# The low halves of split weights, computed on GpSimd instead of VectorE, in a four-layer conditioned transformer

**Trace summary.** The page is one execution under the profiler, slowest core; times in us unless marked ns, Lnnn a source line. Parts: engine busy times, 40 slices in busy tenths (PEclk is TensorE's granted clock), DMA queues, the critical chain, the costliest instruction groups (busy, mean ns, idle before and its releaser), DMA issues.

```text
span 2254.0 us, 38957 instructions
## 1 busy us (share of the span) xinstructions
PE 2027.5 (90%) x15592; PEld 1496.4 (66%) x15592; DVE 1314.6 (58%) x2892; ACT 1143.8 (51%) x1705; POOL 245.4 (11%) x359
## 2 busy tenths in 40 slices
PE   6978899899989998999899889899888898999998
PEld 4346478658966994788375656788786556464658
DVE  4757637756773767476547572462445749483823
ACT  2344634573655456545726455553443464637363
POOL 2000001202100210112020000012010101010101
PEclk9687999899989999999889999999998998999999
DMA  5334332343333233333322312446254141314111
GB/s 160 70 110 76 95 101 71 78 112 87 89 77 106 72 88 79 94 97 87 98 66 27 111 12 61 67 86 126 37 92 130 7 123 24 100 14 108 14 12 25
DMA packets 204730, 173.97 MB, mean 77 GB/s; under 512 B 54822, under 2 KB 164678, under 8 KB 204550
## 3 DMA queue, kind: packets, MB, share of 16 engines
q1 hardware_dynamic: 197974, 158.76, 30.3%
q0 software_dynamic: 6576, 12.71, 2.1%
HBM read 125.57 MB, written 40.11 MB: 74 GB/s over the span
## 4 chain that ended last, share of the span: by engine, by line
PE 61%; DVE 19%; ACT 12%; issue 3%; DMA 3%; SPq 2%; POOL 1%; ACTq 0%; POOLq 0%; DVEq 0%
PE PSA L1843 15%; PE PSA L1858 12%; DVE MX L1493 8%; PE PSA L1747 6%; PE PSA L1634 5%; PE PSA L1724 4%; PE PSA L1737 4%; PE PSA L1694 4%; ACT PB L1342 4%; DVE FL L1393 2%; PE PSA L1706 2%; PE PSA L1657 2%; PE PSA L1767 1%; DVE HH L1613 1%; ACT FH L1372 1%
## 5 line engine op out<-in xcount | busy, mean ns | idle before, releaser
L1493 DVE TENSOR_REDUCE MX<-PSA 128x1 f32<-128x512 f32 x768 | 490.3, 682 | 309.2 <-PE PSA L1724 305.2
L1843 PE MATMUL PSA<-A,FH 128*128 128x256 f32 x2520 | 442.6, 291 | 13.5 <-DVE HH L1613 10.8
L1858 PE MATMUL PSA<-FH,HH 128*128 128x288 f32 x2016 | 440.4, 309 | 2.0 <-DVE HH L1613 2.0
L1379 ACT ACTIVATE HH<-PSA 128x512 fp32r<-128x512 f32 x252 | 150.5, 597 | 568.4 <-PE PSA L1843 562.4
L1342 ACT ACTIVATE PB<-PSA 128x1024 f32<-128x1024 f32 x384 | 370.6, 1024 | 104.0 <-PE PSA L1737 103.3
L1843 PEld LDWEIGHTS PSA<-A,FH 128*128 128x128 f32 x2520 | 362.2, 194 | 35.0 <-issue 17.2
L1858 PEld LDWEIGHTS PSA<-FH,HH 128*128 128x128 f32 x2016 | 324.1, 192 | 40.6 <-issue 36.4
L1858 PE MATMUL PSA<-FL,HH 128*128 128x288 f32 x1008 | 300.3, 298 | 0.0
L1252 POOL TENSOR_TENSOR X<-X,TM 128x288 f32<-128x288 f32 x176 | 139.1, 805 | 1466.1 <-DVE TM L1558 1466.0
L1724 PE MATMUL PSA<-KS,QS 54*128 54x512 f32 x768 | 226.4, 515 | 38.9 <-DVE MX L1493 13.3
L1747 PE MATMUL PSA<-PB,VT 128*32 128x512 f32 x1536 | 227.0, 657 | 0.0
(11 more groups left out here) (164 smaller groups left out, 2232.5 us busy)
## 6 DMA issues: line engine op xcount, KB each, us to landing
qkd<-HH SPq DMA_DIRECT2D x48, 504.0 KB
ST<-in_L_cond_w SPq DMA_DIRECT2D x51, 432.0 KB
ST<-in_L_cond_w SPq DMA_DIRECT2D x102, 192.0 KB
QS<-qkd SPq DMA_DIRECT2D x88, 144.0 KB
KS<-qkd SPq DMA_DIRECT2D x88, 144.0 KB
QS<-qkd SPq DMA_DIRECT2D x144, 72.0 KB
KS<-qkd SPq DMA_DIRECT2D x144, 72.0 KB
ST<-in_L_cond_w SPq DMA_DIRECT2D x153, 48.0 KB
```

The source lines that it names most:

```text
L1379: e.activation(r(HH[u][:, 0, :]), PS[bk][:, :], gelu)
L1493: e.reduce_max(MX[p // 2 % 2][:, col:col + 1], PS[bk][:, :], axis=AX.X).then_inc(free[bk], 1)
L1843: m = e.matmul(PS[bk][:, s_ * 256:(s_ + 1) * 256], r(w_), r(x_[:, half * 256:(half + 1) * 256]), start=(z == 0), stop=(z == 6))
L1858: m = e.matmul(PS[bk][:, 0:C], r(HH[u][:, c, tk]), r(w_), start=False, stop=(j == NCH - 1 and z == 2))
```

**Timings so far.**

| | us |
|---|---|
| median of 3 runs | 2263.48 (2255.86 to 2264.01) |
| profiled execution, its time | 2255.86 |
| its span | 2254.0 |
| TensorE busy | 2027.5 (90%) |
| VectorE busy | 1314.6 (58%) |
| ScalarE busy | 1143.8 (51%) |
| GpSimd busy | 245.4 (11%) |

**Task.**

```python
# x (4, 512, 288), cond (4, 288); four layers, 16 heads of 18, hidden size 1152
mod = silu(c) @ w_ada + b_ada                      # shift, scale, gate (twice)
h = modulate(layernorm(x), shift, scale)
qkv = h @ w_qkv + b_qkv
attn = softmax(q @ k.T * 18 ** -0.5); o = attn @ v
x = x + gate * (o @ w_proj + b_proj)
xn = modulate(layernorm(x), shift2, scale2)
# layer 0: 4 experts, top 2 of the gate logits; layers 1 to 3: one MLP
hmid = gelu(xn @ w1 + b1); y = hmid @ w2 + b2
x = x + gate2 * y
```

**Modification.** The subtraction that writes the low part of a split weight moves from VectorE's program, step "fix", to GpSimd's program, step "split". Its operands, its waits and the semaphore that it raises are the same. The three-part fix stays on VectorE.

```diff
@@ pool_program @@
+                elif kind == "split":
+                    key, k, _, m, _ = a
+                    hi, lo, s0, nh, nl, _ = split_of(key)
+                    w.wait_ge(s_whi, m + 1)
+                    e.tensor_tensor(r(lo), ST[k % 2][:, s0:s0 + nl], hi[:, 0:nl], ALU.subtract).then_inc(s_wlo, 1)
@@ dve_program @@
                 if kind == "fix":
                     key, k, m = a
-                    hi, lo, s0, _, nl, (f0, nf) = split_of(key)
+                    hi, _, s0, _, _, (f0, nf) = split_of(key)
                     w.wait_ge(s_whi, m + 1)
                     e.tensor_tensor(r(hi[64:R2 - 1, f0:f0 + nf]), ST[k % 2][64:R2 - 1, s0 + f0:s0 + f0 + nf],
                                     hi[64:R2 - 1, f0:f0 + nf], ALU.subtract).then_inc(s_wfix, 1)
-                    e.tensor_tensor(r(lo), ST[k % 2][:, s0:s0 + nl], hi[:, 0:nl], ALU.subtract).then_inc(s_wlo, 1)
```

**After the run.** The kernel now needs 0.52% more time.

| | before | after |
|---|---|---|
| median | 2263.48 us | 2275.94 us (2266.87 to 2282.1, 11 runs) |
| ratio to before | | 1.0052, 95% interval 1.0035 to 1.007 |
| span of the profiled execution | 2254.0 us | 2274.0 us |

The account below looks back on a forecast made before the run. The prediction took TensorE, busy 2027.5 of 2254.0 us, to bound the kernel. Gains of 11 and some 6 us less about 4 us made 13 us off 2263.5, so 2250 us, range 2222 to 2274.

Parts of the forecast that it names:

- 136 us of VectorE's work: VectorE's subtractions moved to GpSimd: 124.8 us for the low part FL and about 12 us for the other four weight tiles.
- GpSimd has the room; the subtraction takes 1.52 us there, 520 us busy in all: On GpSimd: 544-column subtraction 1.52 us, scaled from 805 ns for 288 columns; 171 cost 260 us; busy some 520 of 2254.
- The change takes 180 subtractions, 10% of its time, off VectorE: On VectorE, mostly in layer 0: 180 subtractions fewer, 10% of its 1314.6 us busy time.
- the sum: Effect on the whole kernel: 17 us won less 4 us lost, 13 us off 2263.5.
- Freed VectorE time is worth 17 us on TensorE's path: TensorE's waits: 11 us from FL in the chain, plus some 6 us of shorter waits for MX, HH and A.
- only a quarter was counted: FL carries 45 us of the chain; TensorE's own queue beside it is nearly as long, so 11 us counted.
- Late weights and late buffers cost 4 us: At the start, WQ and WV splits come 2 and 1 us later; staging buffer frees about a microsecond later when loads are late.
- The strongest way to the other side: GpSimd's in-order queue delays residual additions and stage loads: 0.15 us on 171 pieces, 26 us more, 2276; over 0.5% slower: 0.16.

**Why the prediction was wrong.**

**Main cause.** The prediction took 136 us of VectorE's work for free time once it stood on GpSimd. VectorE's small remaining subtraction, 33x128 with both inputs in SBUF, starts on the same semaphore as GpSimd's large one, and it stands still while GpSimd reads SBUF: 675 ns on average instead of 320, once 6.26 us beside five GpSimd subtractions in a row. VectorE's busy time fell by 41 us, not 136, and in those stalls the score maxima and the hidden tiles, for which TensorE waits, stood behind it: in one such place TensorE was idle for 3.45 us. With the whole low part on GpSimd but that small subtraction replaced by a write-only instruction, the kernel took 0.9927 of the kernel before; the changed kernel takes 1.0052. Being held therefore costs about 28 us. With all but 8 columns of the low part left out the kernel took 0.9841, 36 us less than before, so the rest, about 19 us, is put down to the low part's coming late from GpSimd. That 36 gained less 28 and 19 gives back the measured loss says nothing more, as the three are differences between the same four times. A kernel of its own bears out the size of the second: with GpSimd made to spend 1.3 us per piece on writing ahead of the 8 columns, it took 0.9902, 14 us more than without.

Point by point:

- *GpSimd has the room; the subtraction takes 1.52 us there, 520 us busy in all.* Right: 1.40 us and 504.3 us. Room was not the question.
- *The change takes 180 subtractions, 10% of its time, off VectorE.* Wrong: the failed step. VectorE was freed of 3%, as the sum had no term for what GpSimd's reading does to the two-input instructions that stay on VectorE. (The subtractions are 184, 2892 instructions less 2708; that alone changes little.) The kernel before had a sign of it: the same small subtraction took 289 ns as a rule and 2182 ns at worst, and the large one 725 and 1199, in a kernel where GpSimd read SBUF for 139 us for its residual additions. The means (320 and 730 ns) hid that.
- *Freed VectorE time is worth 17 us on TensorE's path.* Too small: with the low part cut to 8 columns the time fell by 36 us, of which about 6 can be the low part's being ready sooner (TensorE's wait for it went from 7.3 to 1.5 us). Of the 45 us that the low part's subtraction has in the chain of waits that ended last, only a quarter was counted; that was a guess. Nor does VectorE cause all of TensorE's idle time: for ScalarE's softmax tiles alone TensorE waited 27.5 us before. In that kernel TensorE's idle time (span less busy) is 210.0 us against 226.5 before, and its busy time is down by 18.6, at a granted clock of 0.942 against 0.937 over the span.
- *Late weights and late buffers cost 4 us.* Too small: 14 to 19 us by the two kernels above. TensorE's wait ahead of the matmuls on the low part doubled from 7.3 to 15.6 us. With both subtractions on GpSimd lateness was dearer still: that wait was 28.7 us, VectorE was at 1139.1 us busy with neither subtraction there to be held, and the kernel still took 1.0071.
- *The strongest way to the other side: GpSimd's order delays the residual additions and VectorE's gated terms (TM) behind them, 2276 us.* The number came out by luck, the mechanism did not: VectorE's waits for the residual additions ahead of TM stayed at 2.1 us (2.3 before), and ahead of the layer statistics went from 14.7 to 18.0. That is 3 us of VectorE's time; the loss came mainly from elsewhere.

The chip's rule behind it is one that the Trainium skill states, in "SBUF — State Buffer", section "Who interferes with whom": with two SBUF inputs VectorE contends with a GpSimd instruction that reads SBUF, but not with one that only writes. The runs agree on both halves. A reading GpSimd instruction whose result nobody used, beside the kernel before, stretched VectorE's large subtraction from 730 to 1052 ns and made the kernel 3.9% slower; two GpSimd sets to zero per piece left the small one at 323 ns.

What stays open: the shares of 28 and 19 us come from kernels that change VectorE's work a little as well (a stand-in of 272 ns), and they hold for this mix. The 28 us hold two things, VectorE's work behind the held subtraction and the subtraction's own lateness, for which TensorE waited 4.5 us and GpSimd's reloading of the staging buffer 11.7 (the stand-in cost TensorE 1.3 us of waiting). The 19 us hold whatever else a busier GpSimd does to VectorE. TensorE's busy time also differs between these kernels, 2008.9 us with the cut low part, 2011.6 with the stand-in and 2033.4 in the changed one, at 0.942, 0.945 and 0.934 of full clock. Between the last two the spans differ by 39.3 us, of which TensorE's busy time is 21.8 and its idle time 17.5. How much of the loss runs through the clock was not tried apart.

**What to carry to other kernels.**

Before work is moved from VectorE to GpSimd, list what VectorE will run at the same time: here the subtraction with two SBUF inputs stood still beside it, and the two large groups with a PSUM input did not (682 ns before, 683 and 684 after). Look at the longest durations of such instructions and not only at the mean; 289 ns with a maximum of 2182 is a warning. And price the longer latency at its consumer: here doubling the time of one preparatory step, on an engine that had most of its time free, cost 14 to 19 of the 36 us that the move was worth.

**What the runs showed of the hardware.**

- A held VectorE instruction ends about 0.15 us behind the end of a GpSimd instruction that reads SBUF; so did all 69 of the 171 small subtractions that took over 0.4 us in the changed kernel. For 65 of them it was the first GpSimd instruction to end, also where the next one followed at once. Below, the second of two small subtractions ran from 565.23 to 566.69 us, and VectorE went on at 566.72, in the middle of two GpSimd subtractions in a row (565.10 to 567.91).

```profile
565.02 1.67 DVE L1396 TENSOR_TENSOR FH<-ST,FH 33x128 fp32r<-33x128 f32 x2
566.72 0.69 DVE L1617 TENSOR_TENSOR HH<-PSA,HH 128x512 fp32r<-128x512 f32 x1
```

```profile
565.10 2.81 POOL L1238 TENSOR_TENSOR FL<-ST,FH 128x544 fp32r<-128x544 f32 x2
```

- Four of the 69 were passed over: the one that started at 223.99 us ended only behind the fifth GpSimd subtraction, 6.26 us later, 22 times its own 0.29 us. What sets these four apart no run here shows.
- GpSimd itself is hardly slowed: its 128x544 subtraction took 1399 ns beside VectorE's small ones and 1358 with the write-only stand-in in their place.
- A reading GpSimd instruction that nobody waits for, 211.3 us in all, beside the kernel before, made the kernel 88 us slower.
